# Paired score matmuls, a causal mask added by TensorE in batch 0, and W1/W3 work dealt over more slots

**Profiler page.** The page is one execution under the profiler, slowest core; times in us unless marked ns, Lnnn a source line. Parts: engine busy times, 40 slices in busy tenths (PEclk is TensorE's granted clock), DMA queues, the critical chain, the costliest instruction groups (busy, mean ns, idle before and its releaser), DMA issues. The chain is left out here.

```text
span 979.6 us, 18781 instructions
## 1 busy us (share of the span) xinstructions
PE 947.8 (97%) x6404; PEld 652.1 (67%) x6404; DVE 732.3 (75%) x1487; ACT 619.0 (63%) x1284; POOL 337.8 (34%) x588
## 2 busy tenths in 40 slices
PE   8899999799999999999999999999999999999997
PEld 7786555455555565788888875565666656578886
DVE  7877998688998988655655568988989898833343
ACT  4445878588888787643344338888788887833221
POOL 1995663355555444000000013534444344410000
PEclk9999999899999999999999999999999999999999
DMA  9695335523433412892116722232322322171111
GB/s 289 235 307 171 87 101 152 128 77 98 129 78 98 110 44 74 280 361 71 44 54 236 230 73 65 77 87 56 99 66 77 88 69 63 45 320 67 43 43 44
DMA packets 57919, 118.46 MB, mean 121 GB/s; under 512 B 5600, under 2 KB 22624, under 8 KB 57312
## 3 DMA queue, kind: packets, MB, share of 16 engines
q1 hardware_dynamic: 57824, 117.27, 39.5%
HBM read 83.43 MB, written 33.55 MB: 119 GB/s over the span
## 5 line engine op out<-in xcount | busy, mean ns | idle before, releaser
L1161 DVE TENSOR_TENSOR p_lo<-stages,p_hi 128x512 f16<-128x512 f32 (+2 forms) x288 | 204.6, 716 | 56.7 <-ACT p_hi L829 52.5
L1494 PE MATMUL f<-x_hi,w_hi 128*128 128x512 f16 x512 | 195.7, 382 | 9.0 <-DVE hidden L1190 9.0
L1494 PE MATMUL f<-x_hi,w_lo 128*128 128x512 f16 x512 | 196.9, 385 | 0.0
L1494 PE MATMUL f<-x_lo,w_hi 128*128 128x512 f16 x512 | 195.6, 382 | 0.0
L819 ACT ACTIVATE stages<-s 128x512 f32<-128x512 f32 (+2 forms) x288 | 150.7, 523 | 53.9 <-PE s L1455 50.4
L829 ACT ACTIVATE p_hi<-stages 128x512 f16<-128x512 f32 (+2 forms) x288 | 159.6, 554 | 27.9 <-POOL stages L656 12.4
L1455 PE MATMUL s<-qk_st 98*128 98x512 f32 (+2 forms) x384 | 166.2, 434 | 6.3 <-ACT stages L819 6.3
L1148 DVE CUSTOM_DVE_ANT_0 m<-m,causal 128x1024 f32<-128x1024 f32 (+3 forms) x128 | 131.1, 1024 | 2.4 <-PE m L1439 2.3
L656 POOL TENSOR_SCALAR_AFFINE_SELECT stages<-stages 128x128 f32<-128x128 f32 x192 | 59.8, 319 | 188.8 <-ACT stages L819 188.7
L664 POOL TENSOR_TENSOR w_lo<-w,w_hi 128x256 f16<-128x256 f32 x128 | 96.0, 777 | 65.4 <-ACT w_hi L864 53.7
L1228 DVE TENSOR_TENSOR h_lo<-hidden,h_hi 128x1024 fp32r<-128x1024 f32 x32 | 39.2, 1225 | 84.6 <-ACT h_hi L914 84.6
(11 more groups left out here) (200 smaller groups left out, 1960.3 us busy)
## 6 DMA issues: line engine op xcount, KB each, us to landing
qk_st<-qk_parts SPq DMA_DIRECT2D x96, 256.0 KB, 4.3
w<-w1w SPq DMA_DIRECT2D x32, 512.0 KB, 3.6
qk_parts<-qk_hi SPq DMA_DIRECT2D x32, 256.0 KB, 3.4
qk_parts<-qk_lo SPq DMA_DIRECT2D x32, 256.0 KB, 4.3
scan<-w1w SPq DMA_DIRECT2D x12, 512.0 KB, 5.8
wht_in<-w SPq DMA_DIRECT2D x4, 1024.0 KB, 11.0
w_butterflied<-wht_in SPq DMA_DIRECT2D x4, 1024.0 KB, 5.9
w_transformed<-g_hi SPq DMA_DIRECT2D x8, 512.0 KB, 3.1
```

The source lines that it names most:

```text
L1161: dve.tensor_tensor(p_lo[s][:], expd[q % NE][:, 0:end - need], p_hi[s][:], ALU.subtract).then_inc(p_lo_done, 1)
L1494: mm = pe.matmul(F[m][:, 0, :], w, v, start=k == 0, stop=k == GMM - 1)
```

**Timings so far.**

| what | value |
|---|---|
| median of three runs | 976.01 us |
| the profiled execution, its span | 981.31 us, 979.6 us |
| TensorE matmuls busy | 947.8 us, 97% |
| VectorE, ScalarE, GpSimd busy | 732.3, 619.0, 337.8 us |
| heads of batch 0, heads of batch 1 | about 90 to 390 us, about 580 to 860 us |

**Task.**

```python
# x: [2, 1024, 512]; 16 heads of 32; hidden width 2048
xn = layernorm(x)
q, k, v = (proj(xn, W) for W in (Wq, Wk, Wv))          # [b, 16, 1024, 32]
scores = einsum('bhqd,bhkd->bhqk', q, k) / sqrt(32)
scores = where(causal, -inf, scores)
s = einsum('bhqk,bhkd->bhqd', softmax(scores), v) -> [b, 1024, 512] @ Wo.T
hidden = silu(xn @ W1.T) * (xn @ W3.T)                 # [b, 1024, 2048]
g = silu(fwht(hidden) @ W2.T)                          # Walsh-Hadamard along 2048
out = x + s * g
```

**Patch.**

- Scores of two slots are issued together at each even slot.
- In batch 0, for heads 1 to 15, TensorE adds the mask to the diagonal 128 columns of each maxima strip, by a matmul of a bf16 identity with the bf16 mask that accumulates into the bank. VectorE then takes a plain maximum of the strip (`tensor_reduce`). Head 0 and batch 1 keep the instruction of before.
- In the slots with maxima of batch 0, one FFN matmul of the slot is held back and follows the maxima.
- Scaling and high part of W1/W3 are done in halves, dealt over slots 1 to 3.
- The square of a scan tile moves from slot 5 to slot 11, and the scales are computed for two tiles at a time where it was three.
- The bound and the scaling of Wv come one projection group later.

Left out of the diff are the declarations of `ident_b` and the places of `w13_ssq` and `w13_pow` in SBUF.

```diff
--- before.py
+++ after.py
@@ -60,16 +60,16 @@
 MAX_AT = [-3, -2, -1, 0, 1, 3, 4, 5]
 FIRST_MAX_AT = [None, None, 0, 1, 2, 3, 4, 5]
 MT_AT = 7
-NARROW_LAST = (3,)
 V_TOP = 1024.0
 LOWEST = -3e38
 CTX_AT = [7, 10, 15]
 COPY_AT = [8, 4]
-SQUARES_AT, W13_AT = 5, 2
+SQUARES_AT = 11
+SCALE_AT, HIGH_AT = [1, 2], [2, 3]
 WO_AT = [1, 2, 7, 9]
 WV_ABS_AFTER = {5: (0, 1), 6: (2, 3)}
-BOUND_AFTER = 8
-WV_AT = {9: (0, 1), 10: (2, 3)}
+BOUND_AFTER = 9
+WV_AT = {10: (0, 1), 11: (2, 3)}
 MAX_BEFORE = {1: [0], 2: [1, 2], 3: [3, 4], 4: [5, 6], 5: [7]}
 MT_BEFORE = 7
 NB = 4
@@ -84,7 +84,7 @@
 SCAN_AFTER = {10: (1,), 13: (2, 3)}
 SQUARES_AFTER = {8: (0,), 13: (1,)}
 SQUARES_OF_V = {4: (2,), 5: (3,)}
-SCAN_FIRST, SCAN_GROUP = 4, 3
+SCAN_FIRST, SCAN_GROUP = 4, 2
 SPLIT_WK_AFTER, ROOT_AFTER = 1, 2
 BUSY_FIRST, BUSY_LAST = 42, 6
 STATS_AT = [(0, 1), (1, 1)]
@@ -321,7 +321,7 @@
             return X[:, 0, W - len(scan_groups[n]):W]
 
         scan_groups = [range(1), range(1, SCAN_FIRST)] + [range(t, t + SCAN_GROUP) for t in range(SCAN_FIRST, NH, SCAN_GROUP)]
-        SUM_PLAN = {scan_groups[n][-1] - SCAN_FIRST: n for n in range(1, len(scan_groups))}
+        SUM_PLAN = {-1: 1, **{scan_groups[n][-1] - SCAN_FIRST + 1: n for n in range(2, len(scan_groups))}}
 
         def scan_tile(t):
 
@@ -352,6 +352,10 @@
             if t >= TPC:
                 return M[:].rearrange("p b w -> p (b w)")[:, W - half:W + half], [(0, half), (half, 2 * half)]
             return X[:, 0, 0:(t + 1) * P], [(0, (t + 1) * P)]
+
+        def masked_by_matmul(n):
+
+            return 0 < n < NH
 
         def ct_bank(t):
 
@@ -605,8 +609,12 @@
         def _(pool):
             pool.memset(ident[:], 0.0).then_inc(const_ready, 1)
             pool.memset(causal[:], 0.0).then_inc(const_ready, 1)
-            pool.wait_ge(const_ready, 2)
+            pool.memset(ident_b[:], 0.0).then_inc(const_ready, 1)
+            pool.wait_ge(const_ready, 3)
             pool.affine_select(out=ident[:], in_=ident[:], compare_op=ALU.not_equal, fill=1.0, base=0,
+                               pattern=[[-1, P]], channel_multiplier=1).then_inc(const_ready, 1)
+
+            pool.affine_select(out=ident_b[:], in_=ident_b[:], compare_op=ALU.not_equal, fill=1.0, base=0,
                                pattern=[[-1, P]], channel_multiplier=1).then_inc(const_ready, 1)
 
             pool.affine_select(out=causal[:, S - P:S], in_=causal[:, S - P:S], compare_op=ALU.is_ge,
@@ -658,7 +666,7 @@
 
             def w13_low(n, piece):
 
-                pool.wait_ge(w13_hi_done, n + 1)
+                pool.wait_ge(w13_hi_done, 2 * n + piece // 2 + 1)
                 at = (slice(None), piece // 2, slice(piece % 2 * (D // 2), (piece % 2 + 1) * (D // 2)))
                 pool.wait_ge(w13_scaled, 2 * n + piece // 2 + 1)
                 pool.tensor_tensor(w13_lo[n % 2][at], w13[at], w13_hi[n % 2][at], ALU.subtract
@@ -794,22 +802,23 @@
                     act.activation(vparts[:, t, :, 0:DH], group_bank(g).rearrange("p (h d) -> p h d", h=NH),
                                    ACT.Copy).then_inc(proj_hi_done, 1)
                     if t == 1:
-                        scale_w13(b * NH)
-                        w13_high(b * NH)
+                        for m in range(2):
+                            scale_w13(b * NH, m)
+                        for m in range(2):
+                            w13_high(b * NH, m)
                     if b == 0:
                         for tile in SQUARES_OF_V.get(t, ()):
                             w13_squares(tile)
                     if t == MT_BEFORE - 1:
                         maxima_hi(b * NH)
 
-            def scale_w13(n):
+            def scale_w13(n, m):
 
                 act.wait_ge(w13_in, (n + 1) * 16)
                 if n < NH:
                     act.wait_ge(w13_scale_step, scale_steps(n))
-                for m in range(2):
-                    act.activation(w13[:, m, :], w13[:, m, :], ACT.Copy, scale=w13_scale[:, n % NH:n % NH + 1]
-                                   ).then_inc(w13_scaled, 1)
+                act.activation(w13[:, m, :], w13[:, m, :], ACT.Copy, scale=w13_scale[:, n % NH:n % NH + 1]
+                               ).then_inc(w13_scaled, 1)
 
             def exp(q):
                 c, k = STEPS[q % NS]
@@ -854,14 +863,11 @@
                 act.activation(scan_tile(n) if n else w13_hi[0][:], scan_tile(n), ACT.Square,
                                accum_out=w13_ssq[:, n:n + 1]).then_inc(w13_sum, 1)
 
-            def w13_high(n):
-
-                if n < NH:
-                    act.wait_ge(w13_scale_step, scale_steps(n))
-                act.wait_ge(w13_in, (n + 1) * 16)
+            def w13_high(n, m):
+
                 after(act, ffn_ps, (n - 1) * GROUPS)
-                act.wait_ge(w13_scaled, 2 * n + 2)
-                act.activation(w13_hi[n % 2][:], w13[:], ACT.Copy).then_inc(w13_hi_done, 1)
+                act.wait_ge(w13_scaled, 2 * n + m + 1)
+                act.activation(w13_hi[n % 2][:, m, :], w13[:, m, :], ACT.Copy).then_inc(w13_hi_done, 1)
 
             def maxima_hi(n):
                 act.wait_ge(mt_ps, n + 1)
@@ -891,10 +897,11 @@
                             tanh(n0 + jf, c)
                     if b == 0 and s == SQUARES_AT and j + SCAN_FIRST < NH:
                         w13_squares(j + SCAN_FIRST)
-                    if s == W13_AT - 1 and j + 1 < NH:
-                        scale_w13(n0 + j + 1)
-                    if s == W13_AT and j + 1 < NH:
-                        w13_high(n0 + j + 1)
+                    for m in range(2):
+                        if s == SCALE_AT[m] and j + 1 < NH:
+                            scale_w13(n0 + j + 1, m)
+                        if s == HIGH_AT[m] and j + 1 < NH:
+                            w13_high(n0 + j + 1, m)
                     if g - 1 in MT_PLAN:
                         maxima_hi(n0 + MT_PLAN[g - 1])
                     if 0 <= g - SLOTS - CT_AT - 1 < 2:
@@ -1145,6 +1152,9 @@
                 dve.wait_ge(max_ps, n * NT + r + 1)
                 dve.sem_inc(max_begun, 1)
                 bank, _ = max_parts(t)
+                if masked_by_matmul(n):
+                    dve.tensor_reduce(mx[n % 2][:, t:t + 1], bank, axis=AX.X, op=ALU.max).then_inc(max_done, 1)
+                    return
                 dve.tensor_tensor_reduce(out=bank, in0=bank,
                                          in1=causal[:, S - width:S], scale=1.0, scalar=LOWEST, op0=ALU.add,
                                          op1=ALU.max, accum_out=mx[n % 2][:, t:t + 1]).then_inc(max_done, 1)
@@ -1287,7 +1297,7 @@
                         xt(b + 1, t)
                 finish(NT // 2 - 1, 1)
 
-            dve.wait_ge(const_ready, 4)
+            dve.wait_ge(const_ready, 6)
             for b in range(B):
                 project(b)
                 heads(b)
@@ -1438,6 +1448,9 @@
                 for at, end in parts:
                     mm = pe.matmul(bank[:, at:end], q[0:STACK, t * P:(t + 1) * P], k[0:STACK, at:end],
                                    start=True, stop=True)
+                if masked_by_matmul(n):
+                    mm = pe.matmul(bank[:, t * P:(t + 1) * P], ident_b[:], causal[:, S - P:S], start=False, stop=True,
+                                   skip_group_check=True)
                 mm.then_inc(max_ps, 1)
 
             def transpose_maxima(n):
@@ -1508,16 +1521,14 @@
                         at += end - i
 
                 for g in range(SLOTS + DRAIN):
-                    last = g % NS in NARROW_LAST
-                    if g < SLOTS and not last:
+                    if g < SLOTS and g % 2 == 0:
                         scores(n0 * NS + g)
+                        scores(n0 * NS + g + 1)
                     at = ffn_upto(g - 1)
-                    kept = 1 if g in CTX_PLAN and g < SLOTS else 0
+                    kept = 1 if (g in CTX_PLAN or b == 0 and g in MAX_PLAN) and g < SLOTS else 0
                     some_ffn(at, ffn_upto(g) - kept)
                     for jm, r in MAX_PLAN.get(g, []):
                         maxima(n0 + jm, r)
-                    if g < SLOTS and last:
-                        scores(n0 * NS + g)
                     for first, end in CTX_PLAN.get(g, []):
                         for q in range(first, end):
                             context(n0 * NS + q)
@@ -1601,7 +1612,7 @@
                                 transpose_xn(b + 1, t)
                         down(tp, i)
 
-            pe.wait_ge(const_ready, 4)
+            pe.wait_ge(const_ready, 6)
             for b in range(B):
                 project(b)
                 heads(b)
```

More of the change, by code:

```diff
@@ L132, in build @@
         causal = sb("causal", [P, S], BF16)
+        ident_b = sb("ident_b", [P, P], BF16)
         with ExitStack() as r:
@@ L142, in build @@
         var, std, rstd, tmp = (sb(n, [P, NT], F32) for n in ("var", "std", "rstd", "tmp"))
-        w13_ssq = sb("w13_ssq", [P, JT], F32)
-        w13_pow, w13_scale, w13_half, w13_unscale = (
```

(5 more changed lines are left out.)

**Forecast.** The prediction took TensorE to set the time in the head stages, with batch 0 losing time to waits. It summed -8 -13 +9 -4 = -16 us, with 1 us more from small shifts, to 959 us, range 949 to 969.

**Effect.** The edit saved 1.6% of the run time.

The changed kernel takes 960.6 us (959.57 to 961.34), against 975.65 us for the kernel before beside it. The ratio is 0.984, with a 95% interval of 0.9821 to 0.986: 15 us faster. It is inside the range of 949 to 969 us and 1.6 us from the 959 us that were forecast.

What follows compares the result with a forecast made beforehand.

Steps and rivals of the forecast that it cites:

- One stall: TensorE nearly idle from 175 to 180 us, behind a square's late scan load: 7 us back, about 1 us of lowered clock.
- The pace of the heads: Batch 0 heads, 18.4 us against 16.9: most of 1.5 us each back over about 11 heads, 11 to 16, taken as 13.
- The step that failed: Batch 0 heads: VectorE and ScalarE run late, ScalarE through a 1.05 us square at slot 5; 1.5 us a head lost.
- The term of the accumulator reads: VectorE's maximum loses its read of the accumulator, 0.137 us, eight times a head: 1.1 us of a head's VectorE time.
- The masks: TensorE pays 120 mask matmuls of 128 columns, 0.055 to 0.09 us each: 7 to 11 us, taken as 9.
- The pairing: Scores issued in pairs save matmul-kind switches, 0.02 to 0.03 us for six joins in each of 32 heads: about 4 us.
- The dealt W1/W3 work: Splitting the W1/W3 high part costs ScalarE 0.2 us a head, off the path.
- The rival: ScalarE, nearly 90% of a 17 us head, delays paired scores: about 978 us; chance of same 0.04, slower 0.03.

**Why the prediction was right, and where its reasons were not.**

**The main cause of the 15 us is the place of one square.** With the square of a W1/W3 tile moved alone from slot 5 to slot 11 of a head, the kernel took 962.84 us against 974.71, 12 us of the 15. Beside it, the mask matmuls bring 2 to 3 us, and the rest of the change (pairing, dealt W1/W3 work, a held-back matmul) together about nothing: the whole change without its mask matmuls took 962.78 us, as the moved square alone. The moved square works in two ways, and an experiment separates them.

- **One stall.** The load of one square came behind 2 MB of W2 traffic; ScalarE waited 7.3 us for it and TensorE 6.3 us, and TensorE's granted clock then stood at 0.50 of full speed from 182 to 186 us. With those transfers issued behind that load and the square left in slot 5, the kernel took 971.55 us for 976.76. The forecast was 8 us for the stall and its lowered clock; the two traces show 7.6, the timed runs 5.2 (4.8 by the ratio). Here the step was right, and its size was that of one execution.
- **The pace of the heads.** With the square alone moved, a usual head of batch 0 went from 18.7 to 18.0 us.

**The step that failed is what makes a head of batch 0 long.** The prediction gave the 1.5 us of a head to ScalarE's square and to VectorE's work, and expected them back from the moved square and the 1.1 us of accumulator reads saved. What it left out is GpSimd. In slots 10 and 11 of 11 heads GpSimd does a 1.27 us step of the W2 transform. VectorE's 256-column low part beside it took 1.55 us where it needs 0.42, and in six of the ten usual heads the 384-column one before it took 1.26 us where it needs 0.56. With these steps narrowed to 8 columns (most of that part of the transform left out), and the square still in slot 5, the period fell from 18.7 to 17.7 us and TensorE no longer waited for VectorE. That GpSimd merely had less to do is not the reason: with the mask matmuls added alone the steps kept their full width and the square its slot, the 256-column low part took 0.41 us, and again TensorE did not wait for `hidden`. The trace of before had the control: the one head without such steps took 17.5 us. The square and the steps are not two separate costs. The square takes away VectorE's lead, the steps take what it has not got; moving one gave 0.7 us a head, removing the other 1.0 us, and the whole loss is 1.4 us. That the square acts through VectorE's lead is read from idle times (5.2 us ahead of the 512-column low parts fell to 0.2) and was not tried by itself.

**The term of the accumulator reads was eight times too large.** The forecast added up the records of eight reads, 0.137 us each, to 1.1 us of a head's VectorE time. The records overlap their neighbours. From the start of a maximum to the start of the low part behind it, the plain maximum is 0.09 us quicker over 1024 columns (1.22 and 1.13 us) and 0.01 us quicker at each other width that could be compared, about 0.14 us a head. What counts is one of these hundredths. With the read, GpSimd's second step of a head started 0.01 us ahead of the 256-column low part and held it up, 43 times in the four traces whose heads keep the read (the kernel before, the same with the square moved, the same with the transfers moved, and the changed kernel without its mask matmuls). Without the read both started together, within 2 ns, and the low part went first, 33 times in the three traces with mask matmuls. The plain maximum also has no mask to read from SBUF; that it is the read and not this operand that turns the order is read from the starts, as the two were not tried apart.

**The masks: cost a little under the forecast, gain in another place.** A head of the changed kernel takes 17.80 us in batch 0 and 17.24 us in batch 1, 0.56 us for eight mask matmuls. Taken out of the changed kernel, they made the last two heads of batch 0, which have no steps, 0.43 and 0.48 us shorter. That is 0.05 to 0.07 us each and 6.5 to 8.4 us for all 120; 9 us were forecast. The plain maximum itself is no faster than the one with the mask. By form, before and then after:

```profile
L1148 DVE CUSTOM_DVE_ANT_0 m<-m,causal 128x1024 f32<-128x1024 f32 x6 | 7.3, 1216 | 0.0
...
L1148 DVE DVE_READ_ACCUMULATOR2_ANT mx<- 128x1 f32 x44 | 6.0, 136 | 0.0
```

```profile
L1156 DVE TENSOR_REDUCE mx<-m 128x1 f32<-128x1024 f32 x5 | 6.0, 1209 | 0.0
```

1216 ns became 1209. The Trainium skill, VectorE: DVE Perf Modes, section "The perf-mode tier table", has `tensor_reduce` at its slowest tier for every operand; the trace agrees, with 1209 ns for 1024 elements. The gain comes with the turned order: the low part of slot 10 goes first and GpSimd waits (its step 1.55 us, the low part 0.41). Without the mask matmuls the changed kernel took 962.78 us and TensorE waited 5.7 us for VectorE. So the masks bring 2 to 3 us net, and in the kernel before, added alone, they bring nothing (975.36 for 974.71 us). There the heads with steps became 0.3 to 0.7 us shorter, but the four heads of batch 0 without a loss 0.5 to 0.6 us longer each, one head 1.1 us longer by a late load of its maxima, and batch 1 3.6 us longer with more such loads; the stall stayed.

**The pairing was rightly sized, in a sum with one term missing.** Undone alone it cost 4 to 5 us (964.77 us and a ratio of 0.9891, against 960.6 us and 0.984), where 4 us were forecast; in batch 1 the period is 17.40 us without it and 17.24 with it. But something beside it takes a part back: with scores unpaired and the rest of the change in place a head of batch 1 takes 17.40 us where the kernel before takes 17.31. The dealt W1/W3 work, which the prediction called off the path, is the likely one, and was not tried alone. What is left of both is 1.1 us over batch 1. And where the masks are out, both together bring nothing (962.78 us, against 962.84 with the square alone moved).

**The rival did not come.** ScalarE near 90% of a head was to become what the paired scores wait for. It was busy 41.55 of 50 us in the heads of batch 1 before, 83%, and 42.86 of 50 us in those of batch 0 after. In the heads of batch 0 those waits are 0.5 us in all.

**One part of the two traces is no effect.** The spans differ by 20.2 us (979.6 and 959.4) and the times by 15. Between the batches the profile of before has 214.2 us from the last transposition of one to the first of the next, all seven others have 210.9 to 211.2; in it TensorE waited 1.6 us for a low part behind a late W2 load, and its clock was at 0.83 of full speed from 392 to 402 us. That part, and some of the stall, belongs to one execution. The other terms of the traces are 14.9 us in the heads of batch 0, 1.1 in those of batch 1 and 1.1 ahead of them.

In all, the forecast's sum of -8 for the stall, -13 for the pace, +9 for the masks and -4 for the pairing came near the truth. The 8 was about 5, and the dealt work and the late loads of maxima were not in it. The 13 us were near in size and wrong in reason: with the W2 steps narrowed and the square in slot 5, only 0.4 us a head (17.7 against 17.3) was left for moving the square to bring. That the masks' removal of a read would turn the order of two engines was not foreseen, so that the total came within 2 us is in part luck.

**What to carry to other kernels.**

When a stage runs slower in one part of the program than in another with the same work, list what each engine does in the one and not in the other, GpSimd too, and look for a single period that lacks it: the control is often in the trace. Compare the duration of the same instruction in both places, since a lengthened instruction counts as busy and shows in no list of waits (1.55 us for 0.42 here). Take what an instruction costs from start to start and not from its record (0.01 us for the 0.14 of a read here). And place a long, unhurried instruction behind the slots where the tight chain needs its engine, with its load issued many slots ahead.

**What the runs showed of the hardware.**

- A VectorE `tensor_tensor` with two SBUF inputs does not run more slowly beside a GpSimd `tensor_tensor`; it waits for it. 256 columns took 1.55 us beside a step of 1.27 us that had started 0.01 us earlier, and 0.42 us alone. In every such pair of these traces the low part ended 0.28 to 0.29 us (256 columns), 0.41 to 0.42 us (384) or 0.55 us (512) after a 1.27 us step that had started first, whatever the overlap. With GpSimd 0.01 us ahead it went first all 43 times. With both starts at 249.33 us VectorE took 0.41 and GpSimd 1.55 us, and so in all 33 pairs that started together. Maxima that read PSUM kept their time beside such a step (1.21 us).
- A plain maximum over 1024 PSUM columns takes as long as an add of a mask and a maximum in one instruction, 1209 and 1216 ns. The separate read of the accumulator has a record of 136 ns, but delayed the next instruction by 0.01 us behind a maximum over 128 columns and by 0.09 us behind one over 1024.
- A 128-column bf16 matmul that accumulates a mask costs TensorE 0.05 to 0.07 us in this stream, though its record shows 0.23 us.
- One 0.5 MB load that followed 2 MB of other transfers landed about 9 us after its issue in the trace of before (issued at 171.2, used at 180.2 us), where the median of such loads is 5.8 us; over three executions the wait that it caused was 3.3 to 7.3 us.
